# A joined edge pass: the edges' one-hot moved to ScalarE, longer leads between stages, row loads issued from two queues

### What is the reference?

```python
msg = xl[src_a] + xr[dst_a] + ee
score = jnp.einsum('ehc,hc->eh', jax.nn.leaky_relu(msg, NEG_SLOPE), att)
smax = jax.ops.segment_max(score, dst_a, num_segments=n)
ex = jnp.exp(score - smax[dst_a])
denom = jax.ops.segment_sum(ex, dst_a, num_segments=n)
alpha = ex / (denom[dst_a] + 1e-16)
out = jax.ops.segment_sum(alpha[:, :, None] * xl[src_a], dst_a, num_segments=n)
```

### What was edited?

In the joined pass ScalarE makes `hot` in place of VectorE: four Abs of (node number minus the edge's node), one step at a time, into `away`, and one Relu(1 - x) over the group. The edge rows of `val` are loaded two by ScalarE, as before, and two by SyncE. `sums` runs two groups ahead instead of one, `hotT` is made three ahead instead of two, `product` and `add` come 14 slots behind instead of 13. `eaT` and `hotT` get four buffers instead of two, `apartT` two of bf16 instead of one of f32; `rescale` comes one slot later in the window.

```diff
-    NV = 4
+    NV, NE, NH, AHEAD = 4, 4, 4, 2
+    TAKE = LAG + AHEAD
...
-        eaT = m.sb("eaT3", [P, 2, GS, P])
-        apartT = m.sb("apartT3", [P, GS * P])
-        hotT = m.sb("hotT3", [P, 2, GS * P], BF16)
+        eaT = m.sb("eaT3", [P, NE, GS, P])
+        apartT = m.sb("apartT3", [P, 2, GS * P], BF16)
+        hotT = m.sb("hotT3", [P, NH, GS * P], BF16)
+        away = m.sb("away3", [P, GS, P], BF16)
...
             @block.sync
+                def edges(it, q):
+                    j, at = q % GR, it * GR + q
+                    s.load(halves, g.t[0:1, bass.ds(at * GS + 2, 2)])
+                    t = [s.snap(r, min_val=0, max_val=ET - 1) for r in halves]
+                    wait(s, s_o, at - NV + 1)
+                    for k in range(2):
+                        s.dma_start(val[:, j % NV, 2 + k, F + 2 * HEADS:FX], a["ea"][bass.ds(t[k], 1), :, :].rearrange("o p w -> p (o w)")
+                                    ).then_inc(s_er[j % NV], 16)
                 def slot(it, q):
+                    if has(it, q, LAG + 2):
+                        edges(it, q - LAG - 2)
...
-                    wait(s, s_z, G - 1)
+                    wait(s, s_z, G - NE + 1)
...
             @block.scalar
                 def places(it, q):
...
-                    wait(e, s_hotT, G)
-                    e.activation(apartT[:, :], dstb[:, h, off:off + GS * P], ACT.Abs, bias=nodes[:, :]).then_inc(s_apart, 1)
-                    wait(e, s_z, G - 1)
+                    wait(e, s_hotT, G - 1)
+                    e.activation(apartT[:, q % 2, :], dstb[:, h, off:off + GS * P], ACT.Abs, bias=nodes[:, :]).then_inc(s_apart, 1)
+                    wait(e, s_z, G - NH + 1)
...
                 def slot(it, q):
-                    if has(it, q, -2):
-                        places(it, q + 2)
+                    if has(it, q, -AHEAD - 1):
+                        places(it, q + AHEAD + 1)
...
+                    if has(it, q, LAG):
+                        j, at = (q - LAG) % GR, G - LAG
+                        wait(e, s_hot, at)
+                        for k in range(GS):
+                            e.activation(away[:, k, :], g.iota_n[:, :], ACT.Abs, scale=-1.0,
+                                         bias=g.drel[:, bass.ds(at * GS + k, 1)]).then_inc(s_away, 1)
+                        wait(e, s_o, at - 1)
+                        e.wait_ge(s_away, (at + 1) * GS)
+                        e.activation(hot[:, j % 2, :, :].rearrange("p k n -> p (k n)"), away[:, :, :].rearrange("p k n -> p (k n)"),
+                                     ACT.Relu, scale=-1.0, bias=1.0).then_inc(s_hot, 1)
                     if has(it, q, LAG - 1):
-                        e.load(regs, g.t[0:1, bass.ds(at * GS, GS)])
+                        e.load(regs, g.t[0:1, bass.ds(at * GS, 2)])
-                        for k in range(GS):
+                        for k in range(2):
                             e.dma_start(val[:, j % NV, k, F + 2 * HEADS:FX], ...
...
             @block.tensor
                 def slot(it, q):
-                    if has(it, q, LAG + 1):
-                        product(it, q - LAG - 1)
-                    if has(it, q, -1):
-                        sums(it, q + 1)
+                    if has(it, q, TAKE):
+                        product(it, q - TAKE)
+                    if has(it, q, -AHEAD):
+                        sums(it, q + AHEAD)
...
             @block.vector
-                def nodes_of(it, q):
-                    G, j = it * GR + q, q % GR
-                    wait(v, s_o, G - 1)
-                    v.tensor_tensor(hot[:, j % 2, :, :], bc_mid(g.iota_n[:, :], GS),
-                                    bc_last(g.drel[:, bass.ds(G * GS, GS)], P), ALU.is_equal).then_inc(s_hot, 1)
...
                 def slot(it, q):
-                    if on and q % WG == 5:
+                    if on and q % WG == 6:
                         rescale(w)
...
-                    if has(it, q, LAG + 1):
-                        add(it, q - LAG - 1)
-                    if has(it, q, LAG - 1):
-                        nodes_of(it, q - LAG + 1)
+                    if has(it, q, TAKE):
+                        add(it, q - TAKE)
                     if has(it, q, LAG):
                         share(it, q - LAG)
```

More of the change, by code:

```diff
@@ L2307, in fused_pass @@
         s_b = [m.sem(f"s_b3{i}") for i in range(2)]
-        s_ea = [m.sem(f"s_eaT3{i}") for i in range(2)]
+        s_ea = [m.sem(f"s_eaT3{i}") for i in range(NE)]
         s_er = [m.sem(f"s_ea3{i}") for i in range(NV)]
@@ L2318, in fused_pass @@
         s_v8, s_hot, s_val, s_o, s_out = m.sem("s_v83"), m.sem("s_hot3"), m.sem("s_val3"), m.sem("s_o3"), m.sem("s_out3")
+        s_away = m.sem("s_away3")
         Sp, Mp, Ep = win[:, 0:HC], win[:, HC:2 * HC], rps[:, 0:HC]
@@ L2329, in window, with slots @@
             return w, (q // WG + 1) % 2, not isinstance(w, int) or 0 <= w < TURNS3
[L2331 to L2335, removed]
+        def slots(slot, eng, first=1):
+            for it in range(first):
                 for q in range(GR):
                     slot(it, q)
-            for q in range(NGRP - FULL * GR + LAG + 1):
+            with eng.Fori(first, FULL) as it:
+                for q in range(GR):
+                    slot(it, q)
+            for q in range(NGRP - FULL * GR + TAKE):
                 slot(FULL, q)
@@ L2365, in _ @@
                 regs = [s.alloc_register(f"t3{j}") for j in range(GS)]
+                halves = [s.alloc_register(f"h3{j}") for j in range(2)]
+                def edges(it, q):
[6 more added lines that the diff above has]
+                                    ).then_inc(s_er[j % NV], 16)
                 def positions(it, q):
@@ L2386, in slot @@
                     t = [s.snap(r, min_val=0, max_val=ET - 1) for r in regs]
-                    wait(s, s_z, G - 1)
+                    wait(s, s_z, G - NE + 1)
                     for k in range(GS):
-                        s.dma_start(eaT[0:DE, q % 2, k, :], a["eaT"][bass.ds(t[k], 1), :, :].rearrange("o p w -> p (o w)")
-                                    ).then_inc(s_ea[q % 2], 16)
+                        s.dma_start(eaT[0:DE, q % NE, k, :], a["eaT"][bass.ds(t[k], 1), :, :].rearrange("o p w -> p (o w)")
+                                    ).then_inc(s_ea[q % NE], 16)
                 positions(0, 0)
@@ L2393, in _ @@
                     s.dma_start(g.vec[n][:, :], a["L3_gnn_" + n].partition_broadcast(P)).then_inc(g.s_early, 16)
-                slots(slot, s)
+                slots(slot, s, 2)
                 s.wait_ge(s_z, NGRP)
@@ L2401, in _ @@
             def _(e):
-                regs = [e.alloc_register(f"e3{j}") for j in range(GS)]
+                regs = [e.alloc_register(f"e3{j}") for j in range(2)]
                 def places(it, q):
@@ L2409, in places @@
                         e.wait_ge(s_b[h], 16 * (it * (GR // 4) + q // 4 + 1))
-                    wait(e, s_hotT, G)
-                    e.activation(apartT[:, :], dstb[:, h, off:off + GS * P], ACT.Abs, bias=nodes[:, :]).then_inc(s_apart, 1)
-                    wait(e, s_z, G - 1)
+                    wait(e, s_hotT, G - 1)
+                    e.activation(apartT[:, q % 2, :], dstb[:, h, off:off + GS * P], ACT.Abs, bias=nodes[:, :]).then_inc(s_apart, 1)
+                    wait(e, s_z, G - NH + 1)
                     wait(e, s_apart, G + 1)
-                    e.activation(hotT[:, q % 2, :], apartT[:, :], ACT.Relu, scale=-1.0, bias=1.0).then_inc(s_hotT, 1)
+                    e.activation(hotT[:, q % NH, :], apartT[:, q % 2, :], ACT.Relu, scale=-1.0, bias=1.0).then_inc(s_hotT, 1)
                     if q % WG == 0:
                         wait(e, s_hotT, G + 1)
-                        e.activation(hd0[:, q // WG % 2:q // WG % 2 + 1], hotT[:, q % 2, 0:1], ACT.Copy).then_inc(s_hd0, 1)
+                        e.activation(hd0[:, q // WG % 2:q // WG % 2 + 1], hotT[:, q % NH, 0:1], ACT.Copy).then_inc(s_hd0, 1)
                 def slot(it, q):
@@ L2453, in _ @@
                 e.wait_ge(s_ini, 1)
-                places(0, 0)
-                places(0, 1)
+                for q in range(AHEAD + 1):
+                    places(0, q)
                 slots(slot, e)
@@ L2467, in sums @@
                     wait(t, s_zd, G - 1)
-                    t.wait_ge(s_ea[b], 64 * (it * (GR // 2) + q // 2 + 1))
+                    t.wait_ge(s_ea[q % NE], 64 * (it * (GR // NE) + q // NE + 1))
                     wait(t, s_hotT, G + 1)
@@ L2472, in sums @@
                         for i in range(3):
-                            t.matmul(zk, hotT[:, b, k * P:(k + 1) * P], g.xr3[:, bass.ds(T[k] * (3 * F) + i * F, F)],
+                            t.matmul(zk, hotT[:, q % NH, k * P:(k + 1) * P], g.xr3[:, bass.ds(T[k] * (3 * F) + i * F, F)],
                                      start=i == 0, stop=False)
-                        ins = t.matmul(zk, eaT[:, b, k, :], g.We[:, :], start=False, stop=True)
```

(4 more changed lines are left out.)

### Where does the old version spend its time?

One profiled execution on the slowest core, in us unless ns is written; L12 is line 12 of the kernel. 1 busy time (PEld: TensorE's weight loads), 2 busy tenths in 40 slices (PEclk: granted clock), 3 DMA queues, 4 the chain that ended last, 5 costly groups with the idle time before them and its releaser, 6 DMA issues. The chain is left out here.

```text
span 4705.8 us, 85680 instructions
## 1 busy us (share of the span) xinstructions
PE 3376.7 (72%) x18318; PEld 2524.9 (54%) x18319; DVE 3422.9 (73%) x10605; ACT 1452.9 (31%) x3601; POOL 2702.4 (57%) x2677
## 2 busy tenths in 40 slices
PE   0477777777758888849994999767676766666753
PEld 0366666666644444425552566556666666666641
DVE  5788888888879888853333222478888888888858
ACT  1355555555534444420000000222222222222202
POOL 1577777777727777777773000176666666666514
PEclk9856555555668888969997999878888888888856
DMA  6577777777743333328885556343434333334420
GB/s 119 176 239 256 239 258 238 257 240 254 241 144 107 96 96 96 96 63 177 192 198 146 188 190 194 101 109 102 103 99 104 102 100 100 100 103 104 103 56 27
DMA packets 822090, 695.35 MB, mean 148 GB/s; under 512 B 538544, under 2 KB 717732, under 8 KB 808430
## 3 DMA queue, kind: packets, MB, share of 16 engines
q1 hardware_dynamic: 552746, 449.58, 32.5%
q0 software_dynamic: 97584, 175.68, 13.6%
q10 hardware_dynamic: 171540, 68.00, 6.0%
HBM read 510.64 MB, written 108.55 MB: 132 GB/s over the span
## 5 line engine op out<-in xcount | busy, mean ns | idle before, releaser
L2358 POOL DMA_INDIRECT ring<-xl_rows,idx x880 | 909.7, 1034 | 1026.0 <-DVE idx L2527 515.1
L435 POOL DMA_INDIRECT ringa<-x_sign_pos,idxa x880 | 870.6, 989 | 303.6 <-issue 294.4
L987 POOL DMA_INDIRECT edge_counts<-edge_cnt,places x832 | 823.7, 990 | 359.6 <-issue 271.1
L2486 PE MATMUL ops<-val,hot 128*128 128x200 f32 x1760 | 472.0, 426 | 451.9 <-DVE hot L2674 262.9
L2486 PEld LDWEIGHTS ops<-val,hot 128*128 128x128 f32 x1760 | 384.0, 240 | 495.7 <-issue 405.8
L520 PE MATMUL sela<-hota,endsa 128*128 128x128 f32 x1760 | 404.8, 402 | 133.5 <-ACT endsa L461 115.8
L1905 PE MATMUL pss<-x3s,mats 128*128 128x385 bf16 x2401 | 408.5, 332 | 82.7 <-DMA mats<-edge_counts 77.5
L2475 PE MATMUL zps<-We,eaT 128*128 128x128 f32 x1760 | 449.7, 342 | 0.0
L2668 DVE TENSOR_TENSOR out<-out,ops 128x200 f32 x880 | 317.9, 361 | 176.6 <-PE ops L2486 60.2
L520 PEld LDWEIGHTS sela<-hota,endsa 128*128 128x128 f32 x1760 | 347.1, 293 | 151.4 <-issue 92.6
L2048 PE MATMUL psd<-x3d,matd 128*128 128x384 bf16 x2401 | 391.8, 327 | 35.3 <-DVE x3d L2079 35.3
(11 more groups left out here) (387 smaller groups left out, 5891.1 us busy)
## 6 DMA issues: line engine op xcount, KB each, us to landing
edge_counts<-zeroa SPq DMA_DIRECT2D x55, 1568.0 KB
matd<-edge_counts SPq DMA_DIRECT2D x12, 6272.0 KB, 20.2
keyb<-edge_keys SPq DMA_DIRECT2D x50, 1216.0 KB
reseta<-resets SPq DMA_DIRECT2D x110, 512.0 KB
dstba<-dst_in_tile_bf ACTq DMA_DIRECT2D x112, 256.0 KB
dstb<-dst_in_tile_bf SPq DMA_DIRECT2D x110, 256.0 KB
eaT<-in_eaT SPq DMA_DIRECT2D x880, 32.0 KB
val<-in_ea ACTq DMA_DIRECT2D x880, 32.0 KB
```

What stands on the lines that cost most here:

```text
L435: p.indirect_dma_start(out=ring[:, k, :], out_offset=None, in_=table, in_offset=bass.IndirectOffsetOnAxis(ap=idx[:, k:k + 1], axis=0)).the ...
L987: p.indirect_dma_start(out=g.M.rearrange("d s -> (d s)").unsqueeze(1), out_offset=bass.IndirectOffsetOnAxis(ap=g.place[:, c:c + 1], axis=0 ...
L2358: p.indirect_dma_start(out=ring[:, q % GR, k, :], out_offset=None, in_=g.xl_rows[0:N, :], in_offset=bass.IndirectOffsetOnAxis(ap=idx[:, (q ...
L2486: ins = t.matmul(ops[j % 2][k // 2][:, (k % 2) * FX:(k % 2 + 1) * FX], hot[:, j % 2, k, :], val[:, j % NV, k, :], start=True, stop=True)
```

### How long did it take before?

| | |
|---|---|
| median of 3 runs | 4713.7 us (4705.25 to 4721.57) |
| profiled execution: its own time, its span | 4707.53 us, 4705.8 us |
| busy, share of the span: TensorE, VectorE, ScalarE, GpSimd | 72%, 73%, 31%, 57% |
| joined pass, about 3050 to 4490 us: TensorE's granted clock in 3400 to 4400 us | 0.84 to 0.85 of full |

### What was predicted before the run?

VectorE was taken to bound the joined pass: 6.61 us a group less 0.69 and up to 0.28, taken as 5.75. 220 groups at 0.86 us save 190 us, minus a few at the end: 4530 us, range 4445 to 4650.

### Faster or slower?

Run time went down by 3.8%.

The changed kernel takes 4533.1 us (median of 8 runs, 4527.6 to 4543.1) against 4711.6 us (8 runs) before: ratio 0.9624, 95% interval 0.9611 to 0.9637, 178 us less. The profiled execution has a span of 4529.6 us.

What follows compares the result with a forecast made beforehand.

Steps and rivals of the forecast that it cites:

- the terms of the steady pass: Per joined-pass group: 0.69 us less for the one-hot, up to 0.28 us for waits; 0.86 us taken, 190 us over 220 groups.
- VectorE sets the rate of the joined pass: Joined pass, steady stretch: VectorE, busy 172.7 of 200 us, sets the 6.61 us a group; TensorE mostly waits for its operands.
- Price of the one-hot: VectorE's order in the joined pass: removing the one-hot saves its 686 ns in each group, on the path.
- The leads take the waits before z away: VectorE, joined pass: wider leads can remove 17.4 us of waits before z over 121 groups, part of 0.28 us a group.
- The leads take the adds' waits for TensorE away: VectorE's adds, joined pass: wider leads can remove the 16.3 us of waits that TensorE ends, part of 0.28 us a group.
- The end of the pass: End of the joined pass: one more slot takes a few us off the 190 us saved.
- ScalarE fits: ScalarE, joined pass: with the added work and half its issues, perhaps 4.7 us a group, under the group's 5.7.
- the way to slower that was named: ScalarE's window stops, some 16 us per eight groups, set 6.8 us a group; about 4755 us; given little, slower overall 0.08.

### Why the forecast total came out, and which of its steps did not

The forecast was 4530 us, with 190 us saved, all of it in the steady pass; the measurement is 4533 us. That the total came within 3 us is luck: the terms of the steady pass were too large, and the gain at the end of the pass was left out.

- **VectorE sets the rate of the joined pass: right, and the main cause.** Taking the one-hot of the edges off VectorE is worth 113 of the 178 us: with it put back alone, the changed kernel takes 4646 us instead of 4533; moved alone, it brings the kernel before from 4709 to 4596 us. That it is VectorE's own time which counts, and not a wait of TensorE for the one-hot, is shown by an equally long VectorE instruction whose result nobody reads: added to the changed kernel it costs 119 us.
- **Price of the one-hot: mis-sized.** The forecast took its recorded 686 ns for each of 220 groups, 151 us. What a group pays is (102.94 - 94.20) / 16 = 0.55 us, from the turns of the loop (16 groups each) with it put back and without it. The timeline of the kernel before shows that the records overlap: the one-hot and the instruction behind it start 0.60 us apart, though each is recorded with 0.68 (3702.66 and 3703.26 us). The Trainium skill says in "Perfetto Trace Analysis", section "Optimizing Scalar/DVE Operations", that an instruction's data access costs VectorE about 60 ns on SBUF, and that the recorded latency holds about twice this, as half of it overlaps with the next instruction; the 0.08 us between 0.68 and 0.60 is near that. Of the 0.05 us between 0.60 and 0.55, about half is idle time at the loop's turn, on average 2.3 us with the one-hot put back and 2.8 us without it. In the drain, the slots behind the last group's scores in which only products and adds are left, the one-hot is nearly free once the products come a slot later: with that slot alone the drain takes 59.0 us with the one-hot still on VectorE, against 57.6 us for the whole change. With the products in their old slot it does count there: moved alone, it shortens the drain from 85.5 to 76.7 us.
- **The leads take the waits before z away: wrong.** z is VectorE's first step of a group. The forecast counted the 17.4 us of idle time before it in 800 us, half of the 0.28 us a group that it gave the longer leads, as waits that these can remove. They are 2.0 to 2.3 us once in 16 groups, at the loop's turn, and the changed kernel has them as well, at 2.4 to 3.4 us. Their label said that nothing in the profile releases them; their spacing of 105.7 us, one turn, would have shown where they belong. The Trainium skill's "Runtime: NRT & Kernel Launch", section "Instruction fetch mechanics", says that a taken branch to a page of code outside the window stalls until it is fetched. That they stand where the loop goes back, and not where it is entered or left, agrees with that; no run here tested it.
- **The leads take the adds' waits for TensorE away: right.** 16.3 us in 800 us became 0.3. Products and adds one slot later, done alone on the kernel before, do it too.
- **The end of the pass: left out, with the wrong sign.** The forecast took off "a few" microseconds for one more slot at the end. Instead the drain fell from 85.5 to 57.6 us. Before, a product began when the slot before had finished its operand, and the add of the same group waited for it, up to 3.3 us each time and 34.2 us in all; one slot more lets them overlap. This slot alone gives 62 us: 32.6 us between the first and the last z (1423.0 to 1390.4) and 26.5 us in the drain (85.5 to 59.0). The products there also ran faster, many in 1.59 us where most had taken 3.00; how much of the 26.5 us that gave was not separated.
- **ScalarE fits: right, with two of the loads on SyncE.** About half of its groups take 4.4 to 4.9 us, the others longer with steps of the window or waits, where 4.7 was forecast, against 5.89 us for VectorE's. So the way to slower that was named, ScalarE's stops at each window setting the rate, did not come: VectorE shows no idle time before it first uses the row that ScalarE makes there. (Its price had a slip: 4.7 us and 16 us per eight groups are 6.7 us a group, not 6.8.) One Abs takes 386 ns recorded and not 310; four in a row take 1.26 us, as forecast, since they overlap. The Trainium skill's "ScalarE: Activation LUTs", section "What ACT_TABLE_LOAD costs", gives about 280 ns plus 0.833 ns an element for an instruction whose bias is read per partition, an estimate of 387 ns for 128 elements, and an overlap of about 93 ns back to back; 386 ns and 1.26 us for four agree. With all four row loads issued by ScalarE a group takes 5.5 us, VectorE begins to wait for that row, 1.0 us a turn, and the kernel takes 4557 us: the two loads on SyncE are worth 23 us, once the one-hot is on ScalarE.

In sum: 0.72 us less for a group instead of the 0.86 forecast, and 28 us from a drain that was not in the sum. The one-hot moved alone gives 113 us and the later products and adds alone 62 us, together 175 of the 178 us. But they do not simply add: the whole change with all four loads left on ScalarE takes only 152 us off, so 23 us of that sum come only with the split of the loads. What the longer lead of the sums and the extra buffers give by themselves was not timed apart; with the one-hot on VectorE, everything but the one-hot gives 63 us, which leaves them about 1 us there.

### What carries over to other kernels?

Price an instruction that leaves a full engine by the distance between the starts of neighbours in the timeline, not by its recorded length (here 0.60 against 0.69 us, with 0.55 us paid), and look at when an idle time repeats before calling it a wait: one that comes once in a loop's turn, where the loop goes back, belongs to the loop. In a software pipeline, see whether a consumer and the producer it waits for stand in adjacent slots: they may overlap in the steady part and take turns in the drain, so that one more slot of lag can shorten the end instead of lengthening it (here 85.5 to 59.0 us). An engine that takes over work must be budgeted with the time that it spends issuing transfers, which its busy share leaves out.

### What did the runs show of the hardware?

VectorE stood still for 1.9 to 3.4 us at each turn of the loop, in all seven kernels. Issuing a 32 KB load at a computed address held ScalarE's queue about 0.46 us (1.85 us for four). And a product of the same shape took 3.00 us for its eight matrix instructions in the drain before and 1.59 us after: TensorE's granted clock was 0.50 of full, its lower level of 1.2 GHz, in the product at 4486.93 us before, and full, 2.4 GHz, in the one at 4331.83 us after. Around them TensorE had been busy for 6.0 of 12 us (4480 to 4492 us before) and for 8.0 of 11 us (4326 to 4337 us after). Part of the 28 us of the drain may have come with the clock; how much was not separated.
